# A two-layer compressed interaction network on eight cores: layer 2's first factor made once by ScalarE, doubled by a DMA and copied to PSUM, with four native pairs turned into split pairs

## What was changed

Before, ACT ran the relu of layer 1's sums three times per chunk: twice into the halves of `hidden_ps` and once into `hidden` in SBUF, which DMAs then permute into `swapped`. After it, for every chunk but the first, ACT runs it once, into `hidden[0:64]`; a DMA copies these rows to `hidden[64:128]`; and at place 8 of the round ACT copies all 128 rows to `hidden_ps` in one instruction. Chunk 0 is made as before. Four native pairs of layer 2, in rounds 3, 6, 10 and 15, become V pairs (in rounds 3 and 10 neighbouring kinds change places too), and the program's end subtracts for a V step among the last two.

```diff
 KINDS = (
-    "NNNPNPNNNP", "PVPNPVPPNP", "PVPNPVPPNP", "PVPNPNPVNP",
-    "PVPNPPPVPN", "PVPPPPNNVP", "PVPPPPNNNP", "PVPNPPPNVP",
-    "PVPNPVPPPN", "PVPNPVPPNP", "PVPNPPNVPN", "PVPNPVPPPN",
-    "PVPNPVPPNP", "PVPNPPPNVP", "PPVPPVNPNP", "VVVPPVPPNN",
+    "NNNPNPNNNP", "PVPNPVPPNP", "PVPNPVPPNP", "PVPNPVPNVP",
+    "PVPNPPPVPN", "PVPPPPNNVP", "PVPPPPNNVP", "PVPNPPPNVP",
+    "PVPNPVPPPN", "PVPNPVPPNP", "PVPPVPNVPN", "PVPNPVPPPN",
+    "PVPNPVPPNP", "PVPNPPPNVP", "PPVPPVNPNP", "VVVPPVPPVN",
 )
+COPY_HIDDEN_AT = 8
-        hidden, swapped = sb("hidden", [HID, C]), sb("swapped", [P, C])
+        hidden, swapped = sb("hidden", [P, C]), sb("swapped", [P, C])
+        def hiddens(chunk):
+            return chunk + 2
 # SyncE, swap(chunk)
                 wait(sp, s_swapped_ps, chunk)
+                if chunk:
+                    wait(sp, s_hidden_ps, hiddens(chunk - 1))
+                    sp.dma_start(hidden[HID:P, :], hidden[0:HID, :]).then_inc(s_doubled, 16)
                 sp.dma_start(swapped[0:QUAD, :], hidden[QUAD:HID, :]).then_inc(s_swapped, 16)
 # TensorE, high_part
                 if step.first() and (step.layer, step.chunk) == (2, 1):
-                    pe.wait_ge(s_hidden_ps, 4)
                     pe.wait_ge(s_hidden, 2)
                 if step.first() and step.layer == 1 and step.chunk > 1:
-                    pe.wait_ge(s_hidden_ps, 2 * step.chunk)
+                    pe.wait_ge(s_hidden_ps, hiddens(0))
 # ScalarE, relu_hidden(chunk)
-                if chunk:
-                    act.wait_ge(s_prod, hidden_half_done(chunk - 1))
-                else:
+                if not chunk:
                     act.wait_ge(s_wsq, 32)
-                for half in range(2):
-                    act.activation(hidden_ps[half * HID:(half + 1) * HID, :], y[0:HID, :],
-                                   ACT.Relu, bias=biases[0:HID, 0:1]).then_inc(s_hidden_ps, 1)
+                    for half in range(2):
+                        act.activation(hidden_ps[half * HID:(half + 1) * HID, :], y[0:HID, :],
+                                       ACT.Relu, bias=biases[0:HID, 0:1]).then_inc(s_hidden_ps, 1)
                 wait(act, s_swapped, 48 * chunk)
-                act.activation(hidden[:, :], y[0:HID, :], ACT.Relu, bias=biases[0:HID, 0:1])\
+                wait(act, s_doubled, 16 * (chunk - 1))
+                wait(act, s_hidden_ps, hiddens(chunk - 1) if chunk else 0)
+                act.activation(hidden[0:HID, :], y[0:HID, :], ACT.Relu, bias=biases[0:HID, 0:1])\
                    .then_inc(s_hidden, 1)
+            def copy_hidden(chunk):
+                act.wait_ge(s_doubled, 16 * chunk)
+                act.wait_ge(s_prod, hidden_half_done(chunk - 1))
+                act.activation(hidden_ps[:, :], hidden[:, :], ACT.Copy).then_inc(s_hidden_ps, 1)
+                if step.at == COPY_HIDDEN_AT and step.round < NCHUNK - 1:
+                    copy_hidden(step.round + 1)
 # VectorE
-                    dve.wait_ge(s_hidden_ps, 2 * (step.chunk + 1))
+                    dve.wait_ge(s_hidden_ps, hiddens(step.chunk))
-            assert all(s.kind != DVE for s in STEPS[-SUB_LAG:])
+            for behind in STEPS[-SUB_LAG:]:
+                if behind.kind == DVE:
+                    subtract(dve, behind)
             sum_last_top(NCHUNK - 1)
```

More of the change, by code:

```diff
@@ L238, in build @@
         s_swapped = sem("s_swapped")
+        s_doubled = sem("s_doubled")
         s_hidden_ps = sem("s_hidden_ps")
@@ L333, in swap @@
                 wait(sp, s_swapped_ps, chunk)
+                if chunk:
+                    wait(sp, s_hidden_ps, hiddens(chunk - 1))
+                    sp.dma_start(hidden[HID:P, :], hidden[0:HID, :]).then_inc(s_doubled, 16)
                 sp.dma_start(swapped[0:QUAD, :], hidden[QUAD:HID, :]).then_inc(s_swapped, 16)
-                sp.dma_start(swapped[QUAD:QUAD + HID, :], hidden[:, :]).then_inc(s_swapped, 16)
+                sp.dma_start(swapped[QUAD:QUAD + HID, :], hidden[0:HID, :]).then_inc(s_swapped, 16)
                 sp.dma_start(swapped[QUAD + HID:P, :], hidden[0:QUAD, :]).then_inc(s_swapped, 16)
```

## What the kernel has to compute

```python
def _cin(x, weights, biases):              # x: (1024, 32, 64)
    hidden, finals = x, []
    for i, (w, b) in enumerate(zip(weights, biases)):   # w0: (128, 32*32), w1: (128, 64*32)
        size = w.shape[0]
        z = jnp.einsum('bhd,bfd->bhfd', hidden, x).reshape(B, hidden.shape[1] * F, D)
        y = jnp.einsum('bcd,oc->bod', z, w) + b[None, :, None]
        y = jax.nn.relu(y)
        if i != n_layers - 1:
            hidden, direct = (y[:, :size // 2, :], y[:, size // 2:, :])
        else:
            direct = y
        finals.append(direct)
    return jnp.concatenate(finals, axis=1).sum(-1)      # (1024, 192)
```

## Where the time went without the edit

| | before |
|---|---|
| time, median of 3 runs | 259.72 us (259.43 to 259.98) |
| profiled execution, its own time | 259.78 us |
| its span, slowest core (6) | 258.0 us |
| spans of the eight cores | 256.0 to 258.0 us |
| PE busy | 249.5 us, 97% |
| DVE busy | 229.2 us, 89% |
| ACT busy | 225.0 us, 87% |
| POOL busy | 226.3 us, 88% |
| chain that ended last | PE 76%, ACT 11%, DMA 4%, issue 4% |

### Profiler output for the unedited kernel

One profiled execution on the slowest core, in us unless ns is written; L12 is line 12 of the kernel. 1 busy time (PEld: TensorE's weight loads), 2 busy tenths in 40 slices (PEclk: granted clock), 3 DMA queues, 4 the chain that ended last, 5 costly groups with the idle time before them and its releaser, 6 DMA issues.

```text
span 258.0 us, 3358 instructions; the slowest of 8 cores (256.0 to 258.0 us)
## 1 busy us (share of the span) xinstructions
PE 249.5 (97%) x904; PEld 170.0 (66%) x904; DVE 229.2 (89%) x223; ACT 225.0 (87%) x490; POOL 226.3 (88%) x106
## 2 busy tenths in 40 slices
PE   7699999999999999999999999999999999999994
PEld 3244577676667777775777767677676767786572
DVE  3689999898999899999989989899997989999761
ACT  2368969899998999999898989989998998998961
POOL 1528999989989989899999898997989899999790
PEclk9889999999999999999999999999999999999999
DMA  6976778866659383794949475593947538421000
GB/s 154 281 244 186 241 165 286 244 205 144 258 129 300 81 254 138 164 285 111 331 79 304 120 190 206 147 291 78 317 115 209 191 108 300 120 116 43 8 0 10
DMA packets 18084, 46.13 MB, mean 179 GB/s; under 512 B 3184, under 2 KB 3408, under 8 KB 18064
## 3 DMA queue, kind: packets, MB, share of 16 engines
q1 hardware_dynamic: 18064, 45.90, 59.7%
HBM read 38.85 MB, written 0.10 MB: 151 GB/s over the span
## 4 chain that ended last, share of the span: by engine, by line
PE 76%; ACT 11%; DMA 4%; issue 4%; DVE 1%; SPq 1%; POOL 1%; ACTq 0%; DVEq 0%
PE y L439 36%; PE y L429 21%; PE y L450 18%; ACT zh L497 4%; ACT top L549 3%; DMA raw_w1b<-w1b 3%; DMA x_row<-x_rows 2%; ACT direct L529 1%; PE y L466 1%; ACT hidden L520 1%; DVE z L714 1%; ACT hidden_ps L516 1%; SPq L323 1%; POOL sq_low L640 0%; POOL folded_w L652 0%
## 5 line engine op out<-in xcount | busy, mean ns | idle before, releaser
L285 POOL TENSOR_TENSOR zl<-z,zh 128x1024 fp32r<-128x1024 f32 x89 | 210.8, 2405 | 12.0 <-ACT zh L497 10.8
L497 ACT ACTIVATE zh<-z 128x1024 fp32r<-128x1024 f32 x89 | 94.1, 1070 | 8.5 <-DVE z L714 8.3
L439 PE MATMUL y<-zh,w2h 128*128 128x512 f32 x180 | 81.0, 450 | 0.9 <-ACT zh L497 0.5
L429 PE MATMUL y<-z,raw_w 128*128 128x512 f32 x152 | 71.3, 592 | 0.0
L439 PE MATMUL y<-zh,w2l 128*128 128x512 f32 x180 | 70.5, 392 | 0.0
L714 DVE TENSOR_TENSOR z<-swapped_ps,x_rot 128x1024 f32<-128x1024 f32 x58 | 68.1, 1214 | 0.3 <-PE y L429 0.3
L714 DVE TENSOR_TENSOR z<-hidden_ps,x_rot 128x1024 f32<-128x1024 f32 x54 | 64.7, 1214 | 1.2 <-ACT hidden_ps L516 0.9
L450 PE MATMUL y<-zl,w2h 128*128 128x512 f32 x180 | 54.7, 401 | 0.0
L285 DVE TENSOR_TENSOR zl<-z_ps,zh 128x1024 fp32r<-128x1024 f32 x29 | 35.4, 1220 | 11.5 <-ACT zh L497 11.4
L439 PEld LDWEIGHTS y<-zh,w2h 128*128 128x128 f32 x180 | 33.8, 188 | 15.8 <-issue 6.9
L429 PEld LDWEIGHTS y<-z,raw_w 128*128 128x128 f32 x152 | 28.6, 189 | 22.3 <-issue 19.4
(11 more groups left out here) (39 smaller groups left out, 172.1 us busy)
## 6 DMA issues: line engine op xcount, KB each, us to landing
x_rot<-x_rots SPq DMA_DIRECT2D x60, 512.0 KB, 7.6
x_row<-x_rows SPq DMA_DIRECT2D x16, 256.0 KB, 4.6
swapped<-hidden SPq DMA_DIRECT2D x32, 64.0 KB, 2.0
swapped<-hidden SPq DMA_DIRECT2D x16, 128.0 KB, 2.4
sq_parts<-sq_high SPq DMA_DIRECT2D x28, 64.0 KB, 2.0
raw_w<-w SPq DMA_DIRECT2D x4, 256.0 KB, 8.5
sq_parts<-sq_low SPq DMA_DIRECT2D x14, 64.0 KB, 1.9
x_sq<-x_own SPq DMA_DIRECT2D x3, 256.0 KB, 3.6
```

Source lines behind the costliest of these rows:

```text
L285: eng.tensor_tensor(zl[:, slot(step), :], from_z, zh[:, slot(step), :].bitcast(F32), ALU.subtract).then_inc(s_low[step.kind], 1)
L429: mm = pe.matmul(y, w[:, step.k * PAIR + j, :], z[:, slot(step), j * C:(j + 1) * C], start=step.first() and j == 0, stop=step.layer == 2 a ...
L439: mm = pe.matmul(y, w[:, step.k * PAIR + j, :], zh[:, slot(step), j * C:(j + 1) * C], start=step.first() and j == 0 and w is wh, stop=Fals ...
L497: act.activation(zh[:, slot(step), :], from_z, ACT.Copy).then_inc(s_high, 1)
```

## Forecast, written ahead of the run

The prediction took PE's work, plus waits through a ring of six buffers, to set the time: 259.7 - 1.4 (PE's four pairs) - 0.3 (ACT's relief) = 258.0 us, range 256.4 to 260.4 us.

## On the chip

The kernel needs nearly the same time, 0.39% less.

The changed kernel took 258.47 us (median of 12 runs, 257.51 to 259.25), the kernel before 259.30 us beside it; the ratio is 0.9961, with a 95% interval of 0.9948 to 0.9975. It is faster by 0.39%, 1.0 us. In some executions cores ran at a lower granted clock and the time was longer (294.55 us for the kernel before); the ratios leave these out, the medians do not.

A forecast was written before the change was run, and what follows sets the result against it.

The forecast's parts named there:

- PE is the fullest engine: Middle of the kernel, 100 to 140 us: PE has no idle time; DVE, ACT and POOL are busy 36.84, 37.69 and 39.13 us.
- the ring: Six buffers couple the engines' stages, so the time is PE's work plus what the others make it wait.
- the relief: ACT, 15 rounds: a copy for two relus saves 10.4 us, four roundings take 4.1; 6.2 net, about 0.3 on the path.
- four native pairs fewer save PE 1.4 us: Layer 2 on PE: a native pair costs about 1.72 us, a split pair 1.38; four changed pairs give back 1.4 us.
- PE hardly waits: PE in the middle of the kernel: the reason ACT's 6.2 us net was expected to bring only about 0.3 us.
- DVE's waits for ACT can pay for its four subtractions: DVE: 10.2 us of waits for ACT's roundings can cover 4.9 us of new subtractions if ACT is now earlier.
- The feared other side: DVE's waits don't shrink, place 8's copy delays a rounding 0.6 us, PE's gain is lost: 262 us; slower by over 0.2%: 0.20.
- the added DMA and the later copy reach the factor in time: Hidden factor of layer 1: the doubling DMA and later copy should reach it before its first product; no loss was counted.

## Looking back

### Why the prediction was right about the time, and wrong about where it came from

**Main cause.** The gain of 1.0 us is what is left of 3.2 us after a loss of 2.2 us (core 0, whose own end moved by 1.0 us). One half of the change shortens PE's work and the other half keeps PE supplied; neither alone makes the kernel faster. At full clock the changed kinds alone took 261.61 us beside 259.34 (1.0% slower), the new factor alone 259.87 (ratio 1.0008, no difference), and both together 258.47 beside 259.30 (0.39% faster).

**That PE is the fullest engine and the ring couples the rest** was right. The stretch of PE's stream from the end of layer 1 of chunk 2 to that of chunk 15 took 2.75 us less (core 0). The kernel that has only the new factor splits them: 1.61 us of waits gone by the relief, 1.14 us by the kinds.

**That four native pairs fewer save PE 1.4 us** was right for three of them: 1.14 us for those of rounds 3, 6 and 10, 0.38 each where 0.34 was forecast. The fourth, in the last round, saved nothing: from the end of chunk 15's layer 1 to the last reduction the kernel with the new factor alone needed 22.96 us, with the kinds as well 23.07 us.

**That the relief of ACT is worth about 0.3 us, since PE hardly waits**, is the term that was mis-sized. With the new factor alone it was worth 1.61 us in the middle and 0.54 us at the end, 2.15 us on core 0. "PE hardly waits" was read from 100 to 140 us, and there it was true: a round, measured from the end of one chunk's layer 1 to the next's, took 14.62, 14.09 and 14.65 us for the three of that window, rounds 5 to 7, before and also with the relief. The waits lay in other rounds: round 2 took 14.90 us before and 14.65 with the relief, round 8 15.13 and 14.64. From 38 to 230 us PE's rows of the kernel before put 1.4 us of waits down to ACT, near the 1.61. What of this came from the work taken off ACT (7.6 us less busy time, with 6.2 forecast) and what from the relus no longer waiting for DVE at place 5 (1.3 us of idle time there before) was not separated.

**That DVE's waits for ACT can pay for its four subtractions** was right, and it was the relief that decided it: these waits fell from 10.2 to 3.3 us while DVE's work rose by 4.8 us. On core 0 they fell from 11.3 to 4.4 us with the new factor alone and to 8.5 with the kinds alone. The feared other side, 262 us because DVE's waits don't shrink and PE's gain is lost, came near in size where the kinds stood alone: 261.61 us, 2.3 more than before. The wait that grew was PE's for ACT's roundings, from 1.4 to 4.7 us, and this kernel has no copy at place 8 that could push a rounding back.

**That the added DMA and the later copy reach the factor in time** was wrong in rounds 0 and 1. The doubling took 6.4 us to land in round 0 on core 0 and 2.2 us at the median; ACT, which stands in order at the copy, waited 3.76 us and rounded nothing meanwhile, and the end of chunk 2's layer 1 came 2.18 us late. Four loads of 512 KB had been issued ahead of it from 18.7 us on; the last took 9.6 us and landed at about 30.6 us, the copy at 30.3. The Trainium skill ("DMA: Bandwidth & Descriptors", section "Queues, rings and completion order") says that on each DMA engine the descriptors of one issuing engine are taken in ring order. By that rule a small copy stands behind the loads that the same engine issued before it, and the trace agrees: copy and last load landed within about 0.3 us of each other. With chunk 1 made without the DMA the wait moved to chunk 2 (8.1 us to land, 259.03 us in all); with chunks 1 and 2 made without it no core waited over 0.9 us at once and the time to 257.40 us, a ratio of 0.9918 to the kernel before, against 0.9943 for the changed kernel on the same chip. The doubling was late once more in the middle, on four of eight cores: at 119.41 us ACT had waited 1.62 us on the slowest core, whose stretch gained 2.02 us where core 0's gained 2.75.

So the forecast of 258.0 us for a result of 258.47 us came from two errors that nearly cancel: a relief taken 1.9 us too small and a loss at the start, 2.2 us, that was left out. The slowest core pays less for the late doubling than core 0 in its one profiled execution (2.2 us). The changed kernel against the one with chunks 1 and 2 made the old way: 254.9 and 253.8 us as the mean over cores, 256.0 and 255.1 us as the mean of the slowest core. That is 1.1 and 0.9 us, from 5 and 6 executions, and the intervals of the two ratios overlap, so its size stays open. That these loads are what delays it is an inference from their place and from the two kernels that made one or two chunks without the DMA; the kernel with the DMA ahead of the loads wasn't tried.

### What to carry to other kernels

When all engines are over 85% busy, a change that moves work between two of them and a change that frees the receiver must be judged together: here the kinds alone made the kernel 1.0% slower, the new factor alone changed nothing, and both together made it 0.4% faster. Read what waits cost from the length of every round against an undisturbed round with the same work, not from one window of 40 us that happens to have none. A small DMA put between two engines that run in order has to be priced by its landing time in the worst round and on the worst core, where loads are under way ahead of it, and that round may get another path.

### What the runs showed of the hardware

- The granted clock differed by chip: on one the same kernel had a mean of 0.90 on its cores and took 277.8 us, on the others 1.00 and 259.3 us. The sign of a change can turn with it: the changed kinds alone gave a ratio of 0.9937 at 0.90 and 1.0101 at 1.00, and at the lower clock ACT was busy for only 32.5 of 40 us (new factor alone, 100 to 140 us), with 36.1 at the full clock.
- One or two cores of an execution were granted the lower level, 0.50 (1.2 of 2.4 GHz), from 12 to 14 us, and 0.66 from 10 to 15 us, in the kernel before (core 6) and after (cores 2 and 6). PE had stood idle for 2.17 us up to 10.35 us on core 2, and for 1.76 us up to 10.63 us on core 3, whose clock did not fall. The matmul that closes chunk 0's layer 1 then started at 15.2 to 15.4 us instead of 12.6 to 13.8, and the core with it was the slowest in both profiled executions.
- An SBUF to SBUF copy of 128 KB took 2.2 us at the median, up to 8.1 us in rounds 0 and 1 and 4.9 us in the middle, with loads of 512 KB issued ahead of it. Cores of the same program differed in it: 6.1 to 6.4 us on cores 0, 2, 4 and 6 and 3.9 to 4.6 us on cores 1, 3, 5 and 7 in one execution; in another of the same kernel core 5 had 6.8 us. In the first execution the ends of the cores lay 4.1 us apart, 2.0 us in the kernel before.
